# Attention and feed-forward kernel: score units of the first group inside the projection rounds, convolution bias by ScalarE

## The diff under test

Group 0's sixteen score units and their maxima go into projection rounds 4 to 7, four in each, and the first two splits and turns of maxima behind them; the choice of the last two groups moves from the stretch of group 0's scores into the next one, beside exponentials. The norm products stand before the q product of a round; the cast of the first split is a maximum of the tile with itself; the rows of ones and masks of the first groups are written earlier, and the PSUM banks are dealt anew. The convolution's bias product goes: ScalarE writes the bias into the bank (seed) after each Silu, and the taps add to it.

```diff
+    FIRST = 4
-                if g == 5:
-                    ones_rows(0, 4)
+                if g == 3:
+                    ones_rows(0, 2)
+                if g == NG - 1:
+                    move_max(sp, 0)
             store_parts(NG - 1)
+            move_max(sp, 1)
+
             load_products(NG - 2)
-            ones_rows(4, 3)
-            for p in range(2):
-                move_max(sp, p)
-
+            ones_rows(2, 5)
...
@@ gpsimd @@
-                if g % 2 == 0 and g >= 4:
-                    mask_rows((g - 4) // 2)
+                if g % 2 == 1 and g >= 3:
+                    mask_rows((g - 3) // 2)
...
-            mask_rows(NSETS - 2)
-            xbo(0)
+            for g in range(3):
+                xbo(g)
             mask_rows(NSETS - 1)
-            for g in range(1, NG):
+            for g in range(3, NG):
                 xbo(g)
...
@@ scalar @@
             for g in range(NG):
                 stage1(g)
+                if g == NG - 2:
+                    maxima(0)
             low(NG - 1)
+            maxima(1)
...
+            def seed(f, b):
+
+                act.activation(ybank[b][:, :], bias_all[:, :], ACT.Copy).then_inc(S["seed_ok"], 1)
+
+            def silu_seed(f, u, b):
+                silu(f, u, b)
+                act.wait_ge(S["z_ok"], G * f + b + 1)
+                seed(f + 1, b)
...
+            for b in range(G):
+                act.wait_ge(S["flags_ok"], b + 1)
+                if b == 0:
+                    act.wait_ge(S["cw_in"], 32)
+                seed(0, b)
             turned_in(0, 0)
...
@@ vector @@
+                dve.tensor_tensor(nmb[p % 2][:, :, 0, :], negmax[p % 2][:, :, :], negmax[p % 2][:, :, :], ALU.max)\
+                    .then_inc(S["nm_hi"], 1)
...
                 if g % 2 == 0:
+                    select_begin((g - 2) // 2)
+                if g >= FIRST:
+
+                    if g == NG - 2:
+                        split(0)
+                    for n in range(4):
+                        maximum(0, 4 * (g - FIRST) + n)
+                if g % 2 == 0:
                     m = (g - 2) // 2
-                    select_begin(m)
                     for i in range(3):
                         select_round(m, i)
...
+            select_begin(NSETS - 1)
+            split(1)
             values(NG - 1)
...
+            beside = {2: lambda: query_masks(0, NSETS - 1), 12: lambda: weight_scales(), 15: lambda: select_end(m)}
             for i in range(ROUNDS):
...
+                beside[4 + i] = lambda i=i: select_round(m, i)
+            attend(1, 0, beside)
+            attend(2, 1)
+            attend(3, 2, {3: lambda: query_masks(NSETS - 1, NSETS)})
...
@@ tensor @@
+            def first_scores(n0, n1):
+
+                if n0 == 0:
+                    pe.wait_ge(prod_in[0], PROD)
+                    pe.wait_ge(mask_in[0], 32)
+                    pe.wait_ge(ones_in[0], 16)
+                for n in range(n0, n1):
+                    for last in s_unit(0, n):
+                        pass
+                    last.then_inc(S["s_done"], 1)
...
                 if g > 0:
                     less_middle(g - 1)
+                    squares(g - 1)
...
+                n = 4 * (g - FIRST)
+                if n >= 0:
+                    first_scores(n, n + 2)
...
                 less(psK, qkp[g][:, 0, 0, :], (S["khi_ok"], g + 1), S["k_less1"])
...
+                if n >= 0:
+                    first_scores(n + 2, n + 4)
+                if g == NG - 2:
+                    pe.wait_ge(S["top_step"], SEL * (NSETS - 2) + 1)
+                    turn_max(0)
...
-                if not (isinstance(f, int) and f < 1):
-                    pe.wait_ge(S["z_ok"], G * (f - 1) + b + 1)
-                pe.matmul(ybank[b][:, :], ones_b[:, :], bias_rows[:, :], start=True, stop=False)
+
+                pe.wait_ge(S["seed_ok"], G * f + b + 1)
                 for tap in range(TAPS):
                     last = pe.matmul(ybank[b][:, :], xqT[u][:, b, tap:tap + T], w1t[:, tap, :],
-                                     start=False, stop=(tap == TAPS - 1))
+                                     start=False, stop=(tap == TAPS - 1), skip_group_check=True)
                 last.then_inc(S["y_ps"], 1)
...
+            for b in range(G):
+                pe.matmul(ybank[b][:, :], ident_b[:, :], w2t[:, :, :].rearrange("p c k -> p (c k)"), start=True, stop=True)\
+                    .then_inc(S["flags_ok"], 1)
```

More of the change, by code:

```diff
@@ L44, in xattn_ffn_kernel @@
     CHUNKS = 4
-    UNUSED = 96
+    UNUSED = 96 + 320
+    FIRST = 4
     ctx_g = ctx_in.rearrange("(g b) t d -> g t b d", b=G)
@@ L70, in xattn_ffn_kernel @@
         cw = sb("cw", [128, CT, TAPS], F32)
-        bias_in = sb("bias_in", [TAPS, HID], F32)
+        bias_all = sb("bias_all", [128, HID], F32)
         wabs = sb("wabs", [128, 2], F32)
@@ L83, in xattn_ffn_kernel @@
         nmb = [sb(f"nmb{i}", [128, 2, 2, H], BF16) for i in range(2)]
+        nmT = [sb(f"nmT{i}", [2 * H, 2 * T], BF16) for i in range(2)]
         stats = sb("stats", [128, G, 6], F32)
@@ L116, in xattn_ffn_kernel @@
         ctxT = sb("ctxT", [128, 2 * T], F32)
-        nmT = [sb(f"nmT{i}", [2 * H, 2 * T], BF16) for i in range(2)]
         w2t = sb("w2t", [128, CT, D], BF16)
         w1t = sb("w1t", [D, TAPS, HID], F32)
-        bias_rows = sb("bias_rows", [128, HID], BF16)
-        ones_b = sb("ones_b", [128, 128], BF16)
         unused = sb("unused", [128, UNUSED], F32)
@@ L131, in xattn_ffn_kernel @@
         parked = op_most[:, NG - 2, :, :, :].rearrange("p f k t -> p (f k) t")
+        wq_sb, wk_sb = [parked[:, 12 + i, :].bitcast(F32)[:, 0:D] for i in range(2)]
         qkp = [parked[:, 6 * (g - 2):6 * (g - 1), :].rearrange("p (f a) t -> p f a t", f=2) if g in (2, 3)
@@ L137, in xattn_ffn_kernel @@
         ctx = whole
-        bias_left = sb("bias_left", [TAPS, HID], F32)
-        bias_part = [sb(f"bias_part{i}", [TAPS, HID], BF16) for i in range(3)]
         wtmp = sb("wtmp", [128, 512], F32)
@@ L186, in xattn_ffn_kernel @@
         block = ctx.enter_context(nc.Block())
[L187 to L190, removed]
+        psX, psC, psQ, psK, psV = bank[0:5]
+        psN = bank[5][:, 0:128]
+        psW = bank[4][:, 0:2]
+        nmbank = bank[5][:, :].bitcast(BF16)[:, 768:1024]
+        pvbank, natbank, tbank, mbank, sbank = bank[0], bank[1], bank[2:4], bank[4], bank[6:8]
         ybank, obank, xqbank = bank[0:4], bank[6], bank[7]
@@ L321, in clear @@
                     if g == NG - 2:
+                        pool.wait_ge(S["wp_ok"], 4)
                         for early in (2, 3):
@@ L389, in _ @@
                         .then_inc(S["wtap_ok"], 1)
[L392 to L414, removed]
             for g in range(3):
@@ L439, in low, with maxima @@
                 act.activation(qkp[g][:, 0, 2, :], psK[:, :], ACT.Identity, bias=bk_c[:, 0:1]).then_inc(S["klo_ok"], 1)
+            def maxima(p):
+                act.wait_ge(S["nm_ps"], p + 1)
+                if p >= 2:
+                    wait_moved(act, p - 2)
+                act.activation(nmT[p % 2][:, :], nmbank[0:2 * H, 0:2 * T], ACT.Copy).then_inc(S["nm_ok"], 1)
             def stage1(g):
@@ L486, in turned @@
                 act.activation(ctxT[:, :], mbank[:, 0:2 * T], ACT.Copy).then_inc(S["cT2_sb"], 1)
[L488 to L492, removed]
             def weights(i):
@@ L508, in attend @@
                     p = 2 * s + n // 8 - 1
-                    if n % 8 == 2 and 0 <= p < NP:
+                    if n % 8 == 2 and 2 <= p < NP:
                         maxima(p)
@@ L545, in stage3 @@
                 if k is not None:
-                    silu(k, ku, 3)
+                    (silu_seed if f is not None else silu)(k, ku, 3)
                     to_grid(k, ku, 0)
@@ L549, in stage3 @@
                 if f is not None:
-                    silu(f, u, 0)
+                    (silu_seed if more else silu)(f, u, 0)
                 if k is not None:
@@ L555, in stage3 @@
                 if f is not None:
-                    silu(f, u, 1)
+                    (silu_seed if more else silu)(f, u, 1)
                 if k is not None:
@@ L561, in stage3 @@
                 if f is not None:
-                    silu(f, u, 2)
+                    (silu_seed if more else silu)(f, u, 2)
                 if k is not None:
@@ L643, in chain, with maximum, split @@
                 dve.wait_ge(S["w_step"], wstep[0])
+            def maximum(s, n):
+                N = UNITS * s + n
+                b, half, q4 = n // 4, n % 2, n % 4 // 2
+                dve.wait_ge(S["s_done"], N + 1)
+                h0 = HP * half + q4
+                dve.tensor_reduce(negmax[N // 8 % 2][:, b % 2, h0:h0 + 7:2],
+                                  sbank[N % SRING][:, :].rearrange("p (h k) -> p h k", h=4),
+                                  AX.X, ALU.max, negate=True).then_inc(S["max_ok"], 1)
+            def split(p):
+                dve.wait_ge(S["max_ok"], 8 * (p + 1))
+                if p >= 2:
```

(138 more changed lines are left out.)

40 lines of the change are left out of this document (7 added, 33 removed).

## The computation

```python
# x = x + xattn(layernorm(x), ctx, ctx);  x = x + ffn(layernorm(x))
q, k, v = split_heads(x @ Wq + bq), split_heads(ctx @ Wk + bk), split_heads(ctx @ Wv + bv)
_, idx = top_k(norm(q, axis=-1), L // 2)
scores = einsum('bhud,bhwd->bhuw', q[idx], k[idx]) / sqrt(dk)
context = einsum('bhuw,bhwd->bhud', softmax(scores), v[idx])
out = zeros.at[idx].set(context) @ Wo + bo
# ffn: activations rounded to 8 bits per token, weights to -1, 0, 1
h = bit_linear(x, w1)                       # 128 -> 512
h = silu(depthwise_conv1d(h, conv_w) + conv_b)   # 3 taps along the tokens
return bit_linear(h, w2)                    # 512 -> 128
```

## Baseline

| what | value |
|---|---|
| median of 3 runs | 353.27 us |
| the profiled execution, its own time | 354.12 us |
| the span of its trace | 352.3 us |
| TensorE busy, whole span | 291.3 us (83%) |
| VectorE, ScalarE, GpSimd busy | 257.6, 198.9, 95.7 us |
| 60 to 80 us: DMA share of 16 engines, granted clock | 1.04, 0.91 |
| 80 to 100 us: TensorE, VectorE busy; DMA; clock | 11.45, 16.68 us of 20; 0.65; 0.65 |
| 100 to 120 us: TensorE, VectorE busy; DMA; clock | 13.27, 16.47 us of 20; 0.34; 0.75 |
| 165 to 185 us: TensorE, VectorE busy; clock | 19.33, 18.05 us of 20; 1.00 |
| 295 to 335 us: TensorE, VectorE, ScalarE busy; clock | 39.84, 25.92, 21.39 us of 40; 1.00 |

### Profiler output for the unedited kernel

How to read it: one execution, slowest core, us unless ns; L and a number is a source line. 1 busy time by engine, 2 the same in 40 slices (tenths; PEclk the granted TensorE clock), 3 DMA queues, 4 the chain that set the end, 5 groups by cost and what they waited for, 6 DMA issues and landing times.

```text
span 352.3 us, 8336 instructions
## 1 busy us (share of the span) xinstructions
PE 291.3 (83%) x3018; PEld 174.0 (49%) x3030; DVE 257.6 (73%) x806; ACT 198.9 (56%) x375; POOL 95.7 (27%) x144
## 2 busy tenths in 40 slices
PE   0886867575629798999999999689999999999953
PEld 0464544353315455566656666444555555455432
DVE  7345858646897789999999996646977977973642
ACT  1375756352017576888788788422655545546542
POOL 7555855540380599700000001110100101100000
PEclk9989898988557899999999999969999999999995
DMA  7458999999503400000000000000010110010001
GB/s 184 76 140 234 268 266 257 289 331 365 198 0 85 104 4 5 7 5 6 5 6 7 4 4 5 3 0 2 0 30 1 32 30 0 30 30 4 30 30 30
DMA packets 25537, 27.32 MB, mean 78 GB/s; under 512 B 2953, under 2 KB 23817, under 8 KB 23948
## 3 DMA queue, kind: packets, MB, share of 16 engines
q1 hardware_dynamic: 24172, 26.43, 26.1%
q10 hardware_dynamic: 816, 0.26, 1.0%
q0 software_dynamic: 512, 0.13, 0.2%
HBM read 17.90 MB, written 8.39 MB: 75 GB/s over the span
## 4 chain that ended last, share of the span: by engine, by line
PE 56%; DVE 14%; SPq 10%; DMA 7%; ACT 6%; issue 5%; ACTq 1%; DVEq 0%
PE bank L1136 24%; PE bank L983 7%; PE bank L1012 7%; DVE negmax L690 5%; PE bank L901 5%; SPq L258 5%; DMA scr<-qkp 4%; DMA bv_r<-in_L_xattn_bv_dram 3%; PE bank L1050 2%; PE bank L1156 2%; PE bank L1146 2%; DVE nmb L698 2%; DVE ctxn L717 2%; PE bank L1134 1%; SPq L218 1%
## 5 line engine op out<-in xcount | busy, mean ns | idle before, releaser
L690 DVE TENSOR_REDUCE negmax<-bank 128x4 f32<-128x512 f32 x128 | 83.8, 684 | 15.1 <-PE bank L983 15.0
L476 ACT ACTIVATE probs<-bank 128x512 f32<-128x512 f32 x128 | 73.7, 596 | 36.6 <-PE bank L999 36.6
L1136 PE MATMUL bank<-w1t,xqT 128*128 128x512 f32 x192 | 89.7, 604 | 1.5 <-ACT xqT L525 1.1
L347 POOL TENSOR_TENSOR rstd<-vare,minus_half 128x4 f32<-128x4 f32 x16 | 16.8, 1048 | 167.8 <-DVE vare L593 167.8
L1136 PEld LDWEIGHTS bank<-w1t,xqT 128*128 128x128 f32 x192 | 37.3, 194 | 34.0 <-issue 33.0
L983 PE MATMUL bank<-op_most 64*128 64x128 bf16 x448 | 45.4, 234 | 9.4 <-DVE negmax L690 8.3
L1012 PE MATMUL bank<-probs,v_all 128*18 128x128 f32 x1024 | 45.0, 284 | 2.6 <-ACT probs L476 1.3
L999 PE MATMUL bank<-op_most 64*128 64x128 bf16 x448 | 43.3, 226 | 2.2 <-DMA op_most<-nmT 2.2
L983 PEld LDWEIGHTS bank<-op_most 64*128 64x128 bf16 x448 | 26.9, 100 | 28.9 <-DVE negmax L690 18.1
L530 ACT ACTIVATE z<-bank 128x512 f32<-128x512 f32 x32 | 18.9, 591 | 29.3 <-PE bank L1136 29.3
L536 ACT ACTIVATE z<-z,zsc 128x512 f32<-128x512 f32 x32 | 21.2, 712 | 20.9 <-DVE zsc L800 20.9
(11 more groups left out here) (135 smaller groups left out, 477.4 us busy)
## 6 DMA issues: line engine op xcount, KB each, us to landing
op_most<-scr SPq DMA_DIRECT2D x42, 256.0 KB, 7.0
scr<-qkp SPq DMA_DIRECT2D x6, 768.0 KB, 8.9
ctx_sb<-in_ctx_dram SPq DMA_DIRECT2D x8, 256.0 KB, 6.8
out_dram<-osb SPq DMA_DIRECT2D x8, 256.0 KB, 2.3
x_all<-in_x_dram SPq DMA_DIRECT2D x3, 512.0 KB, 6.6
scr<-op_most SPq DMA_DIRECT2D x2, 768.0 KB, 9.1
op_last<-scr SPq DMA_DIRECT2D x6, 256.0 KB, 5.5
op_most<-nmT SPq DMA_DIRECT2D x56, 4.0 KB
```

The lines of the kernel that those rows point to most:

```text
L476: act.activation(probs[N % PRING][:, :], tbank[n % TRING][:, :], ACT.Exp, scale=SCALE).then_inc(S["exp_ok"], 1)
L690: dve.tensor_reduce(negmax[N // 8 % 2][:, b % 2, h0:h0 + 7:2], sbank[N % SRING][:, :].rearrange("p (h k) -> p h k", h=4), AX.X, ALU.max, n ...
L1136: last = pe.matmul(ybank[b][:, :], xqT[u][:, b, tap:tap + T], w1t[:, tap, :], start=False, stop=(tap == TAPS - 1))
```

## Measured

The edit cost 1.5% of the run time.

The changed kernel takes 359.44 us (median of 4 runs, 358.25 to 363.25) where the kernel before takes 353.38 us beside it; the ratio is 1.0151, 95% interval 1.0092 to 1.0209. It is slower by 1.5%. A ratio here is worked out from the fast executions of the kernels that ran side by side, so it is not exactly the quotient of the medians. The span of its trace is 357.5 us against 352.3 us.

What follows compares the result with a forecast made beforehand. It took full DMA engines to bound the projection rounds, VectorE group 0's scores and the next group, and TensorE the last stage: 353.3 - 9.4 - 5.1 = 338.8 us, given as 339, range 331 to 347.

Steps and rivals of the forecast that it cites:

- I estimate the last round to end 8 us later: Projection rounds 4 to 7: four score units (0.4 to 0.6 us each) and four maxima (2.8 us) added per round, partly hidden.
- the old waits for stores: Projection rounds: ScalarE's waits of 5.20 and 3.24 us for a store, with DMA engines full, would hide part of the added work.
- The rows of ones: Projection rounds: the first score unit needs these rows, which are issued behind a full queue; no size given.
- The separate stretch of group 0's score units: After the projections, 81.6 to 98.3 us, paced by VectorE's maxima and choice rounds: its 16.7 us would be removed.
- splitting and turning the last maxima: Between the projections' end and the next group: 1.5 us added.
- the next group: After the projections: VectorE sets 19.5 us with 16 maxima (11), eight choice rounds (5.8) and weighing (2.7), without the long cast.
- the 17.4 that the sum held: Projections' end to group 0's end: 81.6 + 8 + 1.5 + 19.5 = 110.6 instead of 120.0, 9.4 saved despite 8 of delay.
- The convolution bias: Last stage, TensorE full: removing 32 bias products of 0.21 us gives 6.8 us; net 5.1 saved, ScalarE's 32 seeds should fit.
- the flag products and first seeds: Start of the last stage: four flag products and four seeds ahead of the first convolution cost about 1.7 us.
- The rival: Rounds 4 to 7 each grow 6 us and seeds hold convolutions up: 360 us; chance of slower 0.06.

## Looking back

### Why the prediction was wrong

The prediction was 339 us (331 to 347) with 0.91 for faster; the kernel took 359.4 us and was slower by 1.5%. The main cause, stated outright: putting the first group's score units and maxima inside projection rounds 4 to 7 turned rounds that had overlapped into one serial circle through VectorE, so the projections ended 23.4 us later (104.9 instead of 81.5 us). With the units put back behind the rounds and all the rest kept, the kernel took 347.7 us, 3.8% under the changed one, and the projections ended at 83.0 us: 21.9 of the 23.4 us came back.

- **The step that failed: "I estimate the last round to end 8 us later".** It was 23.4. The step priced the added work and let the old waits for stores hide part of it. What counted was order. VectorE works through one queue, and the next group's normalising stood behind this round's maxima and choice. In the kernel before, the next normalising stood behind the choice too, but the choice reads only the norms of the round before: choice and TensorE's round ran side by side, and TensorE waited only 1.8 and 0.5 us for the tokens of rounds 5 and 6. The maxima read score units that stand at the end of TensorE's round. So TensorE's 7.7 us, the maxima's 2.5, the choice's 3.7, GpSimd's 3.4 and the normalising's 4.0 add up to the 21.3 us of round 5, where the step of that round was 8.6. With the next tokens normalised ahead of maxima and choice, and GpSimd's deviation ahead of its mask rows, no instruction less, the kernel took 349.8 us, 3.5% under the changed one, and round 5 took 8.5 us with its score units inside. GpSimd's reordering alone gave nothing.
- **What else held round 4.** The rows of ones, issued behind full queues at 46.5 us, landed at 53.6. The prediction named them and put no number to them. Issued a round earlier alone they gave nothing (ratio 1.014 against 1.015), and GpSimd's deviation ahead of its mask rows alone gave nothing (1.022); both together gave 2.2% (351.1 us). Each wait hid the other.
- **GpSimd.** The prediction missed that the mask rows, moved one round earlier, stand in GpSimd's queue ahead of the next deviation and wait there for the choice. VectorE waited 3.5 and 2.0 us for that value in rounds 4 and 6, and then normalised in 4.0 instead of 1.1 us, as GpSimd's clearing started with it. In the four kernels with GpSimd's order altered round 4 started at 37.8 to 40.3 us, in the changed kernel at 46.1.
- **The clock.** The granted clock in the rounds fell from 0.91 to 0.67. TensorE had stood idle for 7.5 us ahead of round 4, and stood for 11.9 us ahead of round 6. Eight transposes took 1.97 us there and 1.09 us at 25 us, where the clock was 1.00: the lower level, 1.2 GHz, against 2.4 GHz. This lengthened the circle, but followed from it: with the next tokens normalised first the clock was back at 0.90 between 60 and 80 us. How much of the 23.4 us it carries was not measured by itself. The Trainium skill, TensorE: Matmul & The Clock Gate, What's actually happening, says that a clock gate sets the array's clock, 1.2 GHz idle and 2.4 GHz busy, by how busy the array has been recently; the trace agrees.
- **The next stretch, mis-sized.** The separate stretch of group 0's score units, 16.7 us, went, as forecast. But splitting and turning the last maxima took 4.6 us (104.9 to 109.5) instead of 1.5, since the last split stands behind round 7's choice, and the next group took 21.4 us instead of 19.5. The gain between the projections' end and group 0's end was 12.5 us, not the 17.4 that the sum held (9.4 net and 8 of delay).
- **The convolution bias, right in mechanism.** 5.1 us were forecast for taking the bias products out of the last stage, and the stage became 6.3 us shorter. The 32 products of 0.21 us are gone, ScalarE's 32 seeds of 0.6 us fit beside the rest (29.2 us busy of 40), and the flag products and first seeds cost the start of the stage 1.3 us (1.7 forecast). But some 2 us of the 6.3 are luck of the clock in the first six taps (2.84 us against 4.85). Over the traces with this last stage the gain was 3.5 to 6.3 us.
- **The rival.** The way to slower that the prediction named, with a chance of 0.06, was that scores, rows of ones and choice chain up and each of the four rounds grows by 6 us, 24 in all. The event was right and the sum close (23.4), but not its parts: 3.2 us ahead of round 4, then 5.9, 12.8 and 1.7 in rounds 4 to 6 and nothing in round 7. Its 360 us met the 359.4 partly by luck: it had stage 3 lose 1.7 us, where 6.3 were gained, and the middle gain 19.0, where it gained 12.5.

### What to carry to other kernels

Before work is put into a gap of a loop, follow the in-order queue of the engine that takes it: what stands behind it there, and does the new work wait for something late in the round? If the next round's first input stands behind it, two loops that overlapped become one, and the price can be the whole length of the round (21.3 us here instead of 8.6) and not the work that was added. And a wait is worth only what lies between it and the next wait behind it: here two fixes gave nothing one by one and 2.2% together, and taking away a wait that had read 10.6 us gave 3.

### What the runs showed of the hardware

An elementwise VectorE instruction stood still beside GpSimd's clearing. The four normalisations of a round take 1.1 us alone. In the changed kernel's timeline GpSimd starts 0.08 us ahead of them:
```profile
37.54 2.23 POOL L338 DMA_DIRECT2D op_most<-negmask  x4 [5.21 <-DVE negmask L607]
...
39.78 1.04 POOL L347 TENSOR_TENSOR rstd<-vare,minus_half 128x4 f32<-128x4 f32 x1
40.78 3.92 POOL L329 MEMSET op_most<- 128x512 f32 x8
40.86 4.00 DVE L588 TENSOR_SCALAR xn<-x_all,mv,rstd 128x128 f32<-128x128 f32 x4 [3.50 <-POOL rstd L347]
```
The first of the four and the last of the eight, each by itself (timelines of 40.7 to 41 and of 44.4 to 44.9 us):
```profile
40.86 3.32 DVE L588 TENSOR_SCALAR xn<-x_all,mv,rstd 128x128 f32<-128x128 f32 x1 [3.50 <-POOL rstd L347]
...
44.04 0.66 POOL L329 MEMSET op_most<- 128x512 f32 x1
```
The first normalisation took 3.32 us and ended at 44.18, when seven of the eight clearing instructions (0.52 us each) were over; the other three followed within 0.7 us, beside the eighth, which took 0.66 us. So VectorE stood through seven instructions of GpSimd in a row and was not let in between them. In round 6 with GpSimd's deviation moved ahead of its mask rows the four took 5.29 us, and the first alone 4.72, past all eight. In the kernel before, a cast of 5.55 us at 98.86, beside GpSimd's additions (95.79 to 104.36), looks like the same thing: it ended 0.05 us after the last of them. The changed kernel makes that split as a maximum of the tile with itself, in 0.18 us, but not beside such additions, so its form was not put to the test. The Trainium skill, SBUF — State Buffer, Who interferes with whom, says that copies, casts and tensor_scalar can run in VectorE's two-port modes, and that then VectorE and GpSimd take one pair of ports by an exclusive lock, held for a whole instruction. The trace agrees that VectorE was blocked and not merely slowed (3.32 us for one of four instructions that take 1.1 us together); that it got no turn between seven instructions goes further.
